# First attention in blocks of 64 queries by 96 keys, with twelve dense matmuls ahead of its first block

### Which function is being tuned?

```python
NUM_HEADS = 16; WINDOW = 32; HD = 8
qkv = jnp.einsum('bld,ed->ble', xn, w_qkv).reshape(B, L, 3, H, HD)
scores = jnp.einsum('bhqd,bhkd->bhqk', q, k) / jnp.sqrt(jnp.float32(HD))
band = jnp.abs(idx[:, None] - idx[None, :]) <= WINDOW // 2
scores = jnp.where(band[None, None], scores, -jnp.inf)
attn = jax.nn.softmax(scores, axis=-1)
out = jnp.einsum('bhqk,bhkd->bhqd', attn, v)
return residual + jnp.einsum('bld,ed->ble', out, w_out)
```

### What does the change do?

A tile is worked in two blocks of 64 queries by 96 keys. Its 16 heads no longer fit two banks of PSUM at once, so scores, maxima and exponentials are made in two halves of eight heads; the maxima of the halves use banks 0, 1 and 6, 7. The mask is a moving operand of 64 by 96, made bf16 by GpSimd. The rows of maxima are sent by ScalarE's queue and no longer by SyncE's, and SyncE sends the operands of a chunk in the order keys, queries. Ahead of the first block, twelve matmuls of 128 by 512 write banks 6 and 7, whose contents nobody reads.

```diff
-BW, KB = 2 * HALF + 32, P // 32
+BK = 64
+BW = BK + 2 * HALF
...
+JH = HJ // 2
...
-        PR0 = KA[:, :, :].rearrange("p h n -> p (h n)")[:, 0:16 * CHUNK].bitcast(F32)\
-            .rearrange("p (b a n) -> p b a n", b=4, a=2)
+        PR0 = KA[:, :, :].rearrange("p h n -> p (h n)")[:, 0:4 * 2 * H * BW].bitcast(F32)\
+            .rearrange("p (b e a n) -> p b e a n", b=4, e=2, a=2)
...
-        maskB = sb("maskB", [P, HG, QB], BF16)
+        maskf = sb("maskf", [P, BW])
+        band_mask = sb("band_mask", [P, BW], BF16)
...
+        turned_rows = ps[0:48, 6, JH * BW:CHUNK].bitcast(BF16)[:, 0:P]
...
-            weight(maskB[:, :, :], a["maskB"], w2_in)
+            for par in range(2):
+                weight(maskf[BK * par:BK * par + BK, :], a["maskA"][0:BK, 0:BW], mask_in)
...
-            def first_max_rows(tiles):
-
-                for i in tiles:
-                    sp.wait_ge(mrow_ready[0], i + 1)
-                    for par in range(2):
-                        sp.dma_start(QA0[64 * par + ROW_MAX:64 * par + ROW_MAX + 3, :, i * P:(i + 1) * P],
-                                     mrow0[24 * par:24 * par + 24, i % 2, :]).then_inc(band_rows_in[i % 2], 16)
...
-            first_parts(0, 0)
-            first_parts(0, 1)
-            first_parts(1, 1)
-            first_max_rows([0])
-            first_parts(1, 0)
-            first_max_rows([1, 2])
-            first_parts(2, 1)
-            first_max_rows([3])
-            first_parts(2, 0)
-            first_max_rows([4, 5])
-            first_parts(3, 1)
-            first_max_rows([6, 7])
-            first_parts(3, 0)
-            first_max_rows(range(8, NT))
+            for c in range(NC):
+                first_parts(c, 1)
+                first_parts(c, 0)
...
             pe.wait_ge(low_ready[0], 2 * NC)
+            for k in range(12):
+                pe.matmul(ps[:, 6 + k % 2, :], identb[:, :], part(0, k % 3, k % NC), start=True, stop=True)
             pe.wait_ge(v_ready[0], NT // 4)
             pe.wait_ge(zeroed[0], 2)
 
+            pe.wait_ge(mask_ready, 1)
+
             def band_masks(bank):
 
-                for q in range(KB):
+                for s in range(2):
                     for par in range(2):
                         r0 = 64 * par
-                        pe.matmul(ps[32 * q:32 * q + 32, bank + par, :].rearrange("p (j n) -> p j n", j=HJ),
-                                  maskB[r0:r0 + 64, 0, r0:r0 + 32],
-                                  identb[r0:r0 + 64, r0:r0 + 64].unsqueeze(1).to_broadcast([64, HJ, BW]),
+                        pe.matmul(ps[BK * s:BK * s + BK, bank + par, 0:JH * BW].rearrange("p (j n) -> p j n", j=JH),
+                                  identb[r0:r0 + BK, r0:r0 + BK],
+                                  band_mask[r0:r0 + BK, :].unsqueeze(1).to_broadcast([BK, JH, BW]),
                                   start=True, stop=False, skip_group_check=True)
 
-            def reach(kb):
-
-                low = 32 * kb - HALF
+            def reach(m):
+
+                low = BK * m - HALF
                 return low, max(low, 0), min(low + BW, T)
 
-            def a_band(i):
-
-                c = min(i * P + P + HALF - 1, T - 1) // CHUNK
-                pe.wait_ge(k_in[c], 16 * 2 * NPAIR)
-                pe.wait_ge(q_in[i // TPC], 16 * 2 * NPAIR)
+            def a_band(i, e):
+
+                if e == 0:
+                    c = min(i * P + P + HALF - 1, T - 1) // CHUNK
+                    pe.wait_ge(k_in[c], 16 * 2 * NPAIR)
+                    pe.wait_ge(q_in[i // TPC], 16 * 2 * NPAIR)
                 if i >= 1:
-                    pe.wait_ge(a_read[0], i)
-                band_masks(0)
-                for j in range(HJ):
-                    for q in range(KB):
+                    pe.wait_ge(a_read[0], 2 * i - 1 + e)
+                    if e == 1:
+
+                        pe.wait_ge(mrow_ready[0], i)
+                bank = 6 * e
+                band_masks(bank)
+                for jj in range(JH):
+                    for s in range(2):
                         for par in range(2):
-                            r0, c0 = 64 * par, i * P + 32 * q
-                            mm = pe.matmul(ps[32 * q:32 * q + 32, par, BW * j:BW * (j + 1)],
-                                           QA0[r0:r0 + ROWS_A, j, c0:c0 + 32], KA0[r0:r0 + ROWS_A, j, c0:c0 + BW],
+                            r0, c0 = 64 * par, i * P + BK * s
+                            mm = pe.matmul(ps[BK * s:BK * s + BK, bank + par, BW * jj:BW * (jj + 1)],
+                                           QA0[r0:r0 + ROWS_A, JH * e + jj, c0:c0 + BK],
+                                           KA0[r0:r0 + ROWS_A, JH * e + jj, c0:c0 + BW],
                                            start=False, stop=True, skip_group_check=True)
                 mm.then_inc(a_made[0], 1)
 
-            def b_band(i):
-
-                c = min(i * P + P + HALF - 1, T - 1) // CHUNK
-                pe.wait_ge(q_in[c], 16 * 2 * NPAIR)
-                for t in range(0 if i == 0 else i + 1, min(i + 2, NT)):
-                    pe.wait_ge(band_rows_in[t % 2], 32 * (t // 2 + 1))
-                if i >= 1:
-                    pe.wait_ge(exp_done, i)
+            def b_band(i, e):
+
+                if e == 0:
+                    c = min(i * P + P + HALF - 1, T - 1) // CHUNK
+                    pe.wait_ge(q_in[c], 16 * 2 * NPAIR)
+                    for t in range(0 if i == 0 else i + 1, min(i + 2, NT)):
+                        pe.wait_ge(band_rows_in[t % 2], 32 * (t // 2 + 1))
+                if i + e >= 1:
+                    pe.wait_ge(exp_done, 2 * i + e)
                 band_masks(2)
-                for j in range(HJ):
-                    for q in range(KB):
-                        low, q0, q1 = reach(KB * i + q)
+                for jj in range(JH):
+                    for s in range(2):
+                        low, q0, q1 = reach(2 * i + s)
                         for par in range(2):
-                            r0, k0 = 64 * par, PAD + i * P + 32 * q
-                            mm = pe.matmul(ps[32 * q:32 * q + 32, 2 + par, BW * j + q0 - low:BW * j + q1 - low],
-                                           KA0[r0:r0 + ROWS_B, j, k0:k0 + 32], QA0[r0:r0 + ROWS_B, j, q0:q1],
+                            r0, k0 = 64 * par, PAD + i * P + BK * s
+                            mm = pe.matmul(ps[BK * s:BK * s + BK, 2 + par, BW * jj + q0 - low:BW * jj + q1 - low],
+                                           KA0[r0:r0 + ROWS_B, JH * e + jj, k0:k0 + BK],
+                                           QA0[r0:r0 + ROWS_B, JH * e + jj, q0:q1],
                                            start=False, stop=True, skip_group_check=True)
                 mm.then_inc(b_made[0], 1)
 
-            def band_sums(i, later):
-
-                if later:
-
-                    pe.wait_ge(pv_done[0], 2 * i + 1)
-                else:
-                    pe.wait_ge(exp_done, i + 1)
-                    if i >= 1:
-                        pe.wait_ge(o_kept[0], i)
+            def band_sums(i):
+
+                pe.wait_ge(exp_done, 2 * i + 2)
+                if i >= 1:
+                    pe.wait_ge(o_kept[0], i)
                 for g in range(G):
                     for hh in range(HG):
                         h = HG * g + hh
-                        for odd in range(2):
-                            q = 2 * later + odd
-                            low, q0, q1 = reach(KB * i + q)
-                            c0 = g * P + later * BW
-                            mm = pe.matmul(ps[32 * hh:32 * hh + VC, 4 + odd, c0 + q0 - low:c0 + q1 - low],
-                                           V[32 * q:32 * q + 32, i, h, :],
-                                           PR0[32 * q:32 * q + 32, i % 4, h % 2,
-                                               h // 2 * BW + q0 - low:h // 2 * BW + q1 - low],
+                        par, e, jj = h % 2, h // 2 // JH, h // 2 % JH
+                        for s in range(2):
+                            low, q0, q1 = reach(2 * i + s)
+                            mm = pe.matmul(ps[32 * hh:32 * hh + VC, 4 + s, g * BW + q0 - low:g * BW + q1 - low],
+                                           V[BK * s:BK * s + BK, i, h, :],
+                                           PR0[BK * s:BK * s + BK, i % 4, e, par, jj * BW + q0 - low:jj * BW + q1 - low],
                                            start=True, stop=True, skip_group_check=True)
                 mm.then_inc(pv_done[0], 1)
 
             def turn_band(i):
+
                 pe.wait_ge(mparts_ready[0], i + 1)
-                if i >= 2:
-                    pe.wait_ge(mrow_ready[0], i - 1)
-                pe.transpose(ps[:, 6 + i % 2, :].bitcast(BF16)[0:48, 0:P], mparts[:, 0:48],
-                             identb[:, :]).then_inc(mt_made[0], 1)
+                pe.transpose(turned_rows, mparts[:, 0:48], identb[:, :]).then_inc(mt_made[0], 1)
 
             for i in range(NT + BAND_SUM_LAG):
```

(85 more changed lines are left out.)

### Where does the old version spend its time?

One profiled execution on the slowest core, in us unless ns is written; L12 is line 12 of the kernel. 1 busy time (PEld: TensorE's weight loads), 2 busy tenths in 40 slices (PEclk: granted clock), 3 DMA queues, 4 the chain that ended last, 5 costly groups with the idle time before them and its releaser, 6 DMA issues. The chain is left out here.

```text
span 1057.9 us, 23047 instructions
## 1 busy us (share of the span) xinstructions
PE 889.9 (84%) x9284; PEld 294.0 (28%) x9288; DVE 772.4 (73%) x1003; ACT 659.7 (62%) x1320; POOL 79.1 (7%) x261
## 2 busy tenths in 40 slices
PE   3646666764779999999999999999999999887988
PEld 1324444642211111111111111111111111126457
DVE  5512221774579999999999999999999999206753
ACT  2312222544003888888888888888888888984320
POOL 6111110222000000000000000000000000002000
PEclk9655555886555999999999999999999999998999
DMA  3321100003310000000000000000000000010001
GB/s 100 97 82 50 31 6 5 16 8 97 98 44 1 2 2 1 1 2 1 2 1 1 2 1 2 1 1 2 1 1 2 1 1 1 1 51 2 0 11 30
DMA packets 22954, 20.10 MB, mean 19 GB/s; under 512 B 4340, under 2 KB 22260, under 8 KB 22836
## 3 DMA queue, kind: packets, MB, share of 16 engines
q1 hardware_dynamic: 22848, 18.64, 6.3%
HBM read 4.55 MB, written 1.05 MB: 5 GB/s over the span
## 5 line engine op out<-in xcount | busy, mean ns | idle before, releaser
L1199 DVE TENSOR_REDUCE rawmax<-ps 128x1 f32<-128x1024 f32 x512 | 602.8, 1219 | 43.2 <-PE ps L639 39.0
L957 ACT ACTIVATE QA<-ps 128x512 f32<-128x512 f32 x1024 | 529.0, 624 | 79.6 <-PE ps L660 76.8
L639 PE MATMUL ps<-KA,QA 51*128 51x512 bf16 x1024 | 324.7, 403 | 44.4 <-DMA QA<-big 17.6
L660 PE MATMUL ps<-QA,KA 54*128 54x512 bf16 x1024 | 336.7, 387 | 3.6 <-ACT QA L957 1.5
L671 PE MATMUL ps<-QA,vflat 128*9 128x512 f32 x2048 | 268.5, 596 | 3.4 <-ACT QA L957 1.3
L639 PEld LDWEIGHTS ps<-KA,QA 51*128 51x128 bf16 x1024 | 59.8, 95 | 375.3 <-DVE rawmax L1199 322.0
L660 PEld LDWEIGHTS ps<-QA,KA 54*128 54x128 bf16 x1024 | 73.9, 93 | 106.3 <-ACT QA L957 101.6
L557 PE MATMUL ps<-KA,vflat 32*9 32x64 f32 (+1 forms) x2048 | 40.5, 295 | 25.4 <-issue 19.9
L1100 DVE TENSOR_REDUCE rawmax<-ps 128x16 f32<-128x1024 f32 x16 | 19.6, 1225 | 46.4 <-PE ps L517 44.9
L1414 POOL TENSOR_TENSOR minus_max<-zero,rowmax 128x16 f32<-128x16 f32 x16 | 3.6, 223 | 632.9 <-DVE rowmax L1209 632.9
L671 PEld LDWEIGHTS ps<-QA,vflat 128*9 128x9 f32 x2048 | 30.4, 88 | 65.2 <-issue 50.4
(11 more groups left out here) (151 smaller groups left out, 667.1 us busy)
## 6 DMA issues: line engine op xcount, KB each, us to landing
QA<-big SPq DMA_DIRECT2D x96, 64.0 KB
KA<-big SPq DMA_DIRECT2D x72, 64.0 KB
KA<-big SPq DMA_DIRECT2D x24, 66.0 KB
X<-in_x SPq DMA_DIRECT2D x4, 256.0 KB, 3.8
QA<-mrow SPq DMA_DIRECT2D x64, 3.0 KB
out<-X SPq DMA_DIRECT2D x4, 256.0 KB, 2.3
QA<-mrow SPq DMA_DIRECT2D x32, 6.0 KB
KA<-in_ones SPq DMA_DIRECT2D x4, 97.5 KB
```

The source lines that it names most:

```text
L639: mm = pe.matmul(ps[:, 2 * (k % 2) + i, :], QA1[r0:r0 + ROWS_A, j, q0:q0 + P], KA1[r0:r0 + ROWS_A, j, k0:k0 + CHUNK], start=True, stop=True)
L660: pe.matmul(ps[:, ring_bank(r), :], KA1[r0:r0 + ROWS_B, j, PAD + kt * P:PAD + (kt + 1) * P], QA1[r0:r0 + ROWS_B, j, q0:q0 + CHUNK], start= ...
L957: act.activation(PR1[:, (kt % 4) * HG + hh, :], ps[:, ring_bank(r), :], ACT.Exp, scale=HD ** 0.5)\
L1199: v.tensor_reduce(rawmax[:, u % 2, col:col + 1], ps[:, 2 * (k % 2):2 * (k % 2) + 2, :], AX.XY, ALU.max)\
```

### How fast was the old version?

| what | value |
| --- | --- |
| median of 3 executions | 1057.03 us (1056.04 to 1059.55) |
| profiled execution: its own time | 1059.65 us |
| profiled execution: span of the trace | 1057.9 us |
| TensorE matmuls busy | 889.9 us (84%) |
| VectorE busy | 772.4 us (73%) |
| ScalarE busy | 659.7 us (62%) |
| first attention: first mask matmul | 42.90 us |
| first attention: round 4 starts a_band | 62.47 us |
| next stage's first matmul (L465) | 184.14 us |
| granted clock 0 to 50, 50 to 160, 160 to 190 us | 0.84, 0.50, 0.55 |

### What was predicted before the run?

The prediction took TensorE, at half clock with many small matmuls and late instructions, to bound the first attention. Stalls 19 + busy time 8 + transfers 4 = 31 us gained, giving 1026 us, range 1006 to 1043 us.

### Did it help?

Run time went down by 4.6%.

The time went from 1057.42 us to 1008.18 us (medians of 4 executions each; 1006.25 to 1011.96 us after). The ratio is 0.954 with a 95% interval of 0.951 to 0.957: 49 us faster.

A forecast was written before the change was run, and what follows sets the result against it.

The forecast's parts named there:

- a clock that stays full: First attention: if the burst keeps TensorE at full speed, the gain is about 50 us (1007 us).
- Stalls: First attention: TensorE's 39 us standing still, taken for late instructions, should halve with fewer matmuls, about 19 us gained.
- Busy time: First attention: fewer but wider matmuls cut TensorE's busy time by 0.5 us of about 5 us per round, some 8 us.
- Transfers: First attention: own queue ends the 8.2 us wait for rows of maxima; 4 us counted, as operands still arrive near 60 us.
- The clock: First attention: the burst costs nothing, but the clock is expected to fall back, having stayed at 0.50 with 70% busy.
- The case for slower: First attention: maxima and exponentials grow by half, ScalarE issues transfers, halves wait in turn; 8 us a round, 1063 us; slower 0.04.

### Why was the prediction right, and where its steps were off?

The prediction of 1026 us (1006 to 1043 us) held the time, 1008.18 us, near its lower end. It forecast 31 us and 49 us came. That the time lies in the range is in part luck: its low end lies by the 1007 us that the prediction gave for a clock that stays full, and the time came there with a clock of 0.74, by larger gains from stalls and busy time.

- **Main cause.** The first attention runs on TensorE as a great many small matmuls, and the change halves their number, from 273 to 145 a round. With each matmul of scores and sums of the changed kernel cut in two, same blocks, columns, order and transfers, the time was 1054.98 us: 46.8 of the 49 us went away again. That shows that the time hung on the number of matmuls, each with its weight load, and on what comes with it: more late instructions, more busy time and a lower clock. The columns are not what carries it: at the old number, but with 256 x 48 = 12288 columns of scores and sums in a round instead of 256 x 64 = 16384, the time hardly moved. Everything else in the change together (larger blocks, more work for VectorE and ScalarE, the new order of a round, the transfers, the burst) was worth 2 us or so at the old number, a ratio of 0.998. Whether a matmul or its weight load costs the time was not separated.
- **Stalls.** The prediction took TensorE's idle time that nothing explains, 39 us of the stage, for instructions that arrive late, and halved it with their number: 19 us. It fell to 5.8 us, 33 us less. The cause fits: the packets on the instruction queue fell from 73 to 57 as the instructions fell from 23047 to 19040, and with the matmuls cut in two they were 73 again and the unexplained idle time 23.8 us. Before the change 127 matmuls lie between the stalls that end at 130.61 and at 134.28 us. That the stalls are instructions being loaded is argued from this and was not tested apart from their number. The Trainium skill, Advanced Engine Details and Errata, section ISA Cache, says that a line of instructions is 16 KB, 256 instructions; a matmul and its weight load are two. The trace agrees: its stalls lie 127 matmuls apart, a packet is 1.20 MB / 73 = 16.4 KB, and 16 packets fewer go with 4007 instructions fewer. The term was mis-sized, probably because a part of the stalls that are left now falls into waits that are there in any case, of which the sum had none. That they hide there is argued from the rows, not tested by itself.
- **Busy time.** The prediction put 0.5 us a round, 8 us, on wider but fewer matmuls. The busy time of the stage fell by 20.3 us (82.8 to 62.5 us). Putting the number back raised it by 34.8 us. The error is one of method: it let the columns eat up most of what the smaller number saves. But at half clock 85 sums of 48 columns took 1.59 us, 18.7 ns each, and 64 sums of 96 columns 1.49 us, 23.3 ns each: twice the columns cost a quarter more time, and before the change 54 sums of 64 columns took 1.03 us, 19.1 ns each. At full clock 64 sums of 96 columns took 0.96 us, so a part of the 34.8 us, and of the 20.3 us, is the clock (0.50 before, 0.74 after, 0.56 with the matmuls cut), which these runs do not separate.
- **Transfers.** The prediction counted 4 us for sending the rows of maxima by a queue of their own. With the transfers alone in the old kernel the stage was 7.4 us shorter and the time 4 us. Right in size.
- **New waits.** The sum had none. The stage gained a chain: the next tile's scores come behind the turn of this tile's maxima, and TensorE waits 11.2 us for GpSimd's split there, 2.7 us for ScalarE's copy of the turned rows, and 7.5 us instead of 4.8 us for exponentials. TensorE waited ahead of 9 of the 16 turns, and with 1.2 us more in the split the time grew by 14.1 us, so this chain sets most rounds now. Together they grew by 11.2 + 2.7 + (7.5 - 4.8) = 16.6 us, which took back a part of what stalls, busy time and transfers gave.
- **The clock.** The prediction expected full clock to be lost behind the burst, and priced its staying at 50 us. It was lost (0.54 from 45 to 50 us, then 0.50), but it came back at 65 us, which the prediction had not foreseen, and the stage had 0.74 on average. The burst had no part in that: without it the time was 1009.05 us and the clock came back as well. How much of the 49 us the clock gave is not shown, as no run held the changed blocks at half clock. One full round at half clock (turns at 60.42 and 64.92 us) took 4.50 us, one at full clock 4.44 us. But in the first TensorE was busy for all of the 4.50 us, in the second for 3.10 us, so that at half clock a late instruction has no slack to hide in. An estimate: a stall of about 1 us (0.66 to 1.69 us in this trace) on top of each of 12 full rounds would be 12 us.
- **The case for slower.** Maxima and exponentials that grow by half and a ScalarE that sends transfers did make a chain, but its rounds last 4.1 to 5.4 us from one split to the next and not 8 us.

### What carries over to other kernels?

Where many small matmuls take about the same time each whatever their columns (here 18.7 ns for 48 and 23.3 ns for 96), look at their number: halving it can pay even at one and a half times the columns for each. Idle time without a releaser that returns every 130 matmuls or so points the same way. Once TensorE is relieved, look for the chain through the other engines and put its length, per round, beside TensorE's busy time: the longer one is the new round. Before paying for a burst that raises the clock, see in the windows whether the stage's own work keeps it there.

### What was not expected of the hardware?

- The same columns in twice as many matmuls were granted a lower clock. From 50 to 90 us the changed kernel had 0.72 on average with TensorE busy for 28.98 us; cut in two, it had 0.50 with TensorE busy for 28.60 us. So cutting the matmuls went with two costs: their number and a lower clock. Why the clock stayed low is not shown. At half clock in both, 85 sums of 48 columns took 1.59 us and 64 sums of 96 columns 1.49 us, which makes 128 x 1.59 / 85 - 1.49 = 0.9 us more a round for the sums by their number alone.
- Small matmuls on different tiles of the array start very close together: 64 sums of 96 columns and 293 ns took 0.96 us from first start to last end, (960 - 293) / 63 = 11 ns from start to start. The Trainium skill, TensorE: Matmul & The Clock Gate, section "Wait — 56ns, not 53.3ns?", says of matmuls issued back to back "Start-to-start never drops below ≈25 ns however small N is"; in this trace, where they go to eight tiles of the array, it does, and the measured 11 ns decide.
